# Windowed attention with a depthwise convolution: V stored twice, x's halves without gaps, a new order of rows, image ends and tail

## What was changed

V is evicted into a new tile `V`, which holds the two halves of the last two rows contiguously; `attend` reads it there without a stride. From there ScalarE (`vq_high`) and GpSimd (`vq_low`) copy each half into `vq`, in the fours of windows that the convolution reads. The halves of x lose the 15 elements of padding between windows, so `project_qk` reads one contiguous run of 392, and `project_v` takes 64 columns from the start of a window, the last 15 of them now the next window's in place of the padding. In a row TensorE now runs V's first half, q and k, V's second half, q and k, `attend`, `project_out` of the row before, and the scores. At an image's end the next image's q, k, V and scores of row 0 come ahead of the convolution, which has another order of PSUM banks, and each PSUM bank is waited for by itself. ScalarE evicts 7 of the 16 banks of the convolution in place of 8. In the tail all transposes are issued ahead of all stores, and VectorE makes all its splits ahead of all residuals.

```diff
-        CONVB = (VB, VB + 1, SB, SB + 1, QKB, QKB + 1, VB, SB, OB, OB + 1, QKB, VB + 1, SB + 1, QKB + 1, VB, SB)
+        CONVB = (VB, QKB, VB + 1, QKB + 1, SB, SB + 1, VB, VB + 1, OB, OB + 1, QKB, QKB + 1, SB, SB + 1, OB, OB + 1)
         BEFORE = [max((m for m in range(n) if CONVB[m] == CONVB[n]), default=None) for n in range(BANKS)]
-        FIRST, SECOND = 4, 8
-
-        BY_ACT = (0, 2, 4, 6, 8, 10, 12, 14)
+        LAST = {bank: max(n for n in range(BANKS) if CONVB[n] == bank) for bank in range(8)}
...
-        FIRST, SECOND = 4, 8
-
-        BY_ACT = (0, 2, 4, 6, 8, 10, 12, 14)
+        LAST = {bank: max(n for n in range(BANKS) if CONVB[n] == bank) for bank in range(8)}
+
+        FIRST = 4
+
+        BY_ACT = (0, 2, 4, 6, 8, 10, 12)
...
-        xn = sb("xn", [P, 2, 2, KC, N2, DH], F16)
+        xn = sb("xn", [P, 2, 2, KC, PAD], F16)
         q = sb("q", [P, 2, KC, PAD], F16)
         k = sb("k", [P, 2, KC, ROW], F16)
+        V = sb("V", [P, 2, 2, N2 * CP], F16)
...
         def v_parts(u, r, b):
-            x0, n = (r * N2 + b * WB) // YW, WB // YW
-            return (vq[:, u, x0:x0 + n], ps[:, VB + b].rearrange("p (x y c) -> p x c y", x=n, y=YW))
+            return V[:, u, r % 2, b * BANK:(b + 1) * BANK], ps[:, VB + b]
+
+        def vq_parts(u, r, m):
+
+            return (vq[:, u, r * N2 // YW + m], V[:, u, r % 2, m * BANK:(m + 1) * BANK].rearrange("p (y c) -> p c y", y=YW))
...
             for i in range(B):
-                for r in range(N1):
-                    g = i * N1 + r
-                    if i and r == 0:
+                for r in range(1, N1):
+                    if i and r >= 2:
+                        store(i - 1, r - 2)
+                    if i and r >= 3 and i + 1 < B:
+                        load(i + 1, r - 3)
+                    if i and r == 1:
                         turn_xc(i - 1, 0)
-                        turn_xc(i - 1, 1)
-                    if i and r:
-                        store(i - 1, r - 1)
-                    if i and r >= 2 and i + 1 < B:
-                        load(i + 1, r - 2)
-                    if i >= 2 and r < 2:
-                        load(i, N1 - 2 + r)
-                    if i and 0 < r < N1 - 1:
-                        turn_xc(i - 1, r + 1)
-                    if r:
-                        turn_p(g - 1)
+                    if i:
+                        turn_xc(i - 1, r)
+                    turn_p(i * N1 + r - 1)
                 if i:
+                    store(i - 1, N1 - 2)
                     store(i - 1, N1 - 1)
                 turn_p(i * N1 + N1 - 1)
+                if i and i + 1 < B:
+                    for r in range(N1 - 3, N1):
+                        load(i + 1, r)
...
-            turn_xc(last, 0)
-            turn_xc(last, 1)
             for r in range(N1):
-                if r + 2 < N1:
-                    turn_xc(last, r + 2)
+                turn_xc(last, r)
+            for r in range(N1):
                 store(last, r)
...
-                whole = xf[:].rearrange("p k (j t) -> p k j t", t=T)
-                high, low = (xn[:, u, g % 2, :, :, 0:T] for u in range(2))
-                nc.gpsimd.tensor_tensor(high, whole, ones[:].unsqueeze(2).unsqueeze(3).broadcast_to([P, KC, N2, T]),
+                high, low = (xn[:, u, g % 2, :, 0:ROW] for u in range(2))
+                nc.gpsimd.tensor_tensor(high, xf[:], ones[:].unsqueeze(2).broadcast_to([P, KC, ROW]),
                                         ALU.mult).then_inc(xn_hi, 1)
                 pool.wait_ge(xn_hi, g)
-                nc.gpsimd.tensor_tensor(low, whole, high, ALU.subtract).then_inc(xn_lo, 1)
+                nc.gpsimd.tensor_tensor(low, xf[:], high, ALU.subtract).then_inc(xn_lo, 1)
+
+            def vq_low(i, r):
+                g = i * N1 + r
+                if i:
+                    pool.wait_ge(xc_turned[r % 2], 32 * ((g - N1) // 2 + 1))
+                pool.wait_ge(v_lo, 2 * (g + 1))
+                for m in range(2):
+                    c = nc.gpsimd.tensor_copy(*vq_parts(1, r, m))
+                c.then_inc(vq_lo, 1)
...
-                            m = nc.tensor.matmul(tokens(ps[:, QKB + g % 2, 0:ROW]), wqk[:, u, kc, h * P:(h + 1) * P],
-                                                 xn[:, v, r % 2, kc, :, 0:T], start=(n == 0 and kc == 0),
+                            m = nc.tensor.matmul(ps[:, QKB + g % 2, 0:ROW], wqk[:, u, kc, h * P:(h + 1) * P],
+                                                 xn[:, v, r % 2, kc, 0:ROW], start=(n == 0 and kc == 0),
...
-                                                     xn[:, u, r % 2, kc, j], wv[:, v, kc, e],
+                                                     xn[:, u, r % 2, kc, j * T:j * T + DH], wv[:, v, kc, e],
...
-                                        vq[DH * e:DH * (e + 1), v, x, ob * DH:(ob + 1) * DH, y],
+                                        V[DH * e:DH * (e + 1), v, r % 2, j * CP + ob * DH:j * CP + (ob + 1) * DH],
...
+                        pe.wait_ge(vq_hi, N1 * (i + 1))
+                        pe.wait_ge(vq_lo, N1 * (i + 1))
...
-            project_qk(0, 1, (0, 1))
             for i in range(B):
                 ahead = i + 1 < B
-                if i:
-                    conv_is_read(i - 1)
-                    scores(i * N1)
-                    project_v(i, 0, 0)
-                    project_v(i, 0, 1)
-                    project_qk(i, 1, (0, 1))
-                    project_out(i - 1, 0, OB)
                 for r in range(1, N1):
-                    if r > 1:
-                        project_qk(i, r, (0, 1))
                     project_v(i, r, 0)
+                    project_qk(i, r, (0, 1))
                     if taps_first(i, r) is not None:
                         build_taps(taps_first(i, r), r)
+                    project_v(i, r, 1)
                     project_qk(i, r, (2, 3))
-                    project_v(i, r, 1)
-                    if r == N1 - 1:
-                        scores(i * N1 + r)
                     if r >= 2:
                         attend(i, r - 2)
                     if taps_second(i, r) is not None:
                         build_taps(taps_second(i, r), r)
                     if i:
-                        project_out(i - 1, r, OB if r < 2 else QKB)
-                    if r < N1 - 1:
-                        scores(i * N1 + r)
+                        project_out(i - 1, r - 1, QKB)
+                    scores(i * N1 + r)
+                if i:
+                    project_out(i - 1, N1 - 1, OB)
                 if ahead:
                     project_qk(i + 1, 0, (0, 1))
+                    project_v(i + 1, 0, 0)
+                    project_qk(i + 1, 0, (2, 3))
                 attend(i, N1 - 2)
+                if ahead:
+                    project_v(i + 1, 0, 1)
+                    scores((i + 1) * N1)
                 convolve(i, range(FIRST))
-                if ahead:
-                    project_qk(i + 1, 0, (2, 3))
-                convolve(i, range(FIRST, SECOND))
                 attend(i, N1 - 1)
-                convolve(i, range(SECOND, BANKS))
-            conv_is_read(B - 1)
+                convolve(i, range(FIRST, BANKS))
             for r in range(N1):
                 project_out(B - 1, r, (OB, QKB)[r % 2])
...
             def v_high(i, r, b):
                 g = i * N1 + r
-                if i:
-
-                    act.wait_ge(xc_turned[r % 2], 32 * ((g - N1) // 2 + 1))
+                if g >= 2:
+
+                    act.wait_ge(pv_done, g - 1)
+                    act.wait_ge(vq_hi, g - 1)
+                    act.wait_ge(vq_lo, g - 1)
                 act.wait_ge(v_done, 2 * g + b + 1)
                 nc.scalar.mul(*v_parts(0, r, b), 1.0 / UP).then_inc(v_hi, 1)
+
+            def vq_high(i, r):
+                g = i * N1 + r
+                if i:
+
+                    act.wait_ge(xc_turned[r % 2], 32 * ((g - N1) // 2 + 1))
+                act.wait_ge(v_hi, 2 * (g + 1))
+                for m in range(2):
+                    c = nc.scalar.copy(*vq_parts(0, r, m))
+                c.then_inc(vq_hi, 1)
...
             for r in range(N1):
                 xc_low(B - 1, r)
+            for r in range(N1):
                 residual(B - 1, r, (OB, QKB)[r % 2])
```

More of the change, by code:

```diff
@@ L165, in window_attention_block @@
         v_lo = sem("v_lo")
+        vq_hi = sem("vq_hi")
+        vq_lo = sem("vq_lo")
         s_done = sem("s_done")
@@ L364, in _ @@
                                     pattern=[[-1, P]], channel_multiplier=1).then_inc(ident_ready, 1)
-            nc.gpsimd.memset(xn[:].rearrange("p u b k j t -> p (u b k j) t")[:, :, T:], 0.0).then_inc(pads_zero, 1)
+            nc.gpsimd.memset(xn[:].rearrange("p u b k t -> p (u b k) t")[:, :, ROW:], 0.0).then_inc(pads_zero, 1)
             nc.gpsimd.memset(q[:].rearrange("p u o t -> p (u o) t")[:, :, ROW:], 0.0).then_inc(pads_zero, 1)
@@ L381, in split_xn @@
                 if g >= 2:
-                    pool.wait_ge(v_done, 2 * (g - 1))
```

(188 more changed lines are left out.)

## What the kernel has to compute

```python
x = (x - bn_mean) * g + bn_beta                     # folded batch norm
xw = windows(x)                                     # 64 windows of (256, 7, 7) per image
q, k = split(einsum('oc,bchw->bohw', w_qk, xw))     # 4 heads of 64
v = einsum('oc,bchw->bohw', w_v, xw)
attn = softmax(einsum('bnqd,bnkd->bnqk', q, k) / 8)
x_spa = einsum('bnqk,bnkd->bnqd', attn, vh)
c3, c5, c7 = (depthwise(v, w) for w in (w_conv3, w_conv5, w_conv7))   # inside each window
xc = x_spa * attn_w + c3 * c3_w + c5 * c5_w + c7 * c7_w + v
return shortcut + einsum('oc,bchw->bohw', w_proj, image(xc))
```

## Where the time went without the edit

| | |
|---|---|
| time, median of 3 runs | 618.45 us (614.56 to 629.6) |
| profiled execution: time, span of the slowest core | 617.4 us, 615.4 us |
| TensorE busy in the span | 510.1 us (83%) |
| VectorE, ScalarE, GpSimd busy | 352.6 us (57%), 278.5 us (45%), 303.1 us (49%) |
| the chain that ended last | TensorE 69%, DMA 6%, GpSimd 6%, issue 6%, VectorE 6%, SyncE's queue 3%, ScalarE 3% |
| a row of the third image, 328.53 to 341.79 us | 13.26 us, TensorE busy 13.26, VectorE 8.91, ScalarE 7.43, GpSimd 9.15; granted clock 1.00 |
| the second image's end, 265.00 to 303.40 us | 38.40 us, TensorE busy 28.25; granted clock 0.87 |
| last 90 us, 525 to 615 us | TensorE busy 50.08; granted clock 0.75 |

### Its profile

The page is one execution under the profiler, slowest core; times in us unless marked ns, Lnnn a source line. Parts: engine busy times, 40 slices in busy tenths (PEclk is TensorE's granted clock), DMA queues, the critical chain, the costliest instruction groups (busy, mean ns, idle before and its releaser), DMA issues.

```text
span 615.4 us, 26356 instructions; the slowest of 8 cores (604.9 to 615.4 us)
## 1 busy us (share of the span) xinstructions
PE 510.1 (83%) x12117; PEld 378.7 (62%) x12117; DVE 352.6 (57%) x542; ACT 278.5 (45%) x419; POOL 303.1 (49%) x203
## 2 busy tenths in 40 slices
PE   0878899896699999897799999878799999973453
PEld 0556676686567776676467777567577777761121
DVE  8776777753376666633466667534566666442321
ACT  2766566641475654421566545322575554115000
POOL 8235444443767657424586665426568562257000
PEclk9978998997999999996899999797999999876767
DMA  7914222122389999522699999340699974413669
GB/s 204 289 25 52 38 37 38 37 37 36 54 137 154 132 148 143 106 44 22 93 151 169 161 137 146 67 64 3 126 177 122 119 115 73 68 33 68 120 120 173
DMA packets 229885, 62.15 MB, mean 101 GB/s; under 512 B 225424, under 2 KB 229136, under 8 KB 229520
## 3 DMA queue, kind: packets, MB, share of 16 engines
q1 hardware_dynamic: 229776, 60.47, 61.9%
HBM read 14.05 MB, written 12.85 MB: 44 GB/s over the span
## 4 chain that ended last, share of the span: by engine, by line
PE 69%; DMA 6%; POOL 6%; issue 6%; DVE 6%; SPq 3%; ACT 3%; ACTq 0%; POOLq 0%
PE ps L492 22%; PE ps L548 15%; PE ps L505 13%; PE ps L597 12%; POOL O L408 4%; DMA O<-vc 4%; PE ps L521 4%; SPq L312 3%; DMA PT<-ph 2%; PE ps L578 2%; ACT vc L718 2%; DVE bna L809 2%; DVE O L872 1%; POOL ph L400 1%; PE ps L463 1%
## 5 line engine op out<-in xcount | busy, mean ns | idle before, releaser
L492 PE MATMUL ps<-xn,wqk 128*128 128x392 f16 x768 | 147.0, 341 | 9.6 <-DVE taps L899 4.5
L597 PE MATMUL ps<-O,wp 128*128 128x392 f16 x384 | 85.1, 379 | 40.0 <-DMA O<-vc 39.2
L492 PEld LDWEIGHTS ps<-xn,wqk 128*128 128x128 f16 x768 | 70.3, 98 | 66.4 <-issue 15.0
L548 PE MATMUL ps<-vc,PT 64*64 64x64 f16 x3072 | 98.5, 235 | 13.4 <-DMA PT<-ph 10.7
L548 PEld LDWEIGHTS ps<-vc,PT 64*64 64x64 f16 x3072 | 92.6, 127 | 17.9 <-DMA PT<-ph 11.2
L505 PEld LDWEIGHTS ps<-wv,xn 128*64 128x64 f16 x3072 | 88.0, 110 | 22.2 <-issue 20.1
L393 POOL TENSOR_TENSOR Pn<-Pn,rs 128x784 f32<-128x784 f32 x32 | 48.1, 1502 | 105.6 <-DVE rs L863 105.6
L505 PE MATMUL ps<-wv,xn 128*64 128x128 f16 x3072 | 98.0, 220 | 2.0 <-issue 2.0
L597 PEld LDWEIGHTS ps<-O,wp 128*128 128x128 f16 x384 | 38.6, 107 | 79.3 <-DMA O<-vc 33.7
L872 DVE TENSOR_TENSOR O<-ps,awb 128x512 f32<-128x512 f32 x64 | 41.2, 686 | 74.8 <-PE ps L548 74.8
L686 ACT ACTIVATE k<-ps 128x392 f16<-128x392 f32 x64 | 31.3, 498 | 104.0 <-PE ps L492 103.9
(11 more groups left out here) (66 smaller groups left out, 523.1 us busy)
## 6 DMA issues: line engine op xcount, KB each, us to landing
out_x<-xb SPq DMA_DIRECT2D x64, 196.0 KB, 4.0
xb<-in_x SPq DMA_DIRECT2D x34, 196.0 KB, 5.1
xb<-in_x SPq DMA_DIRECT2D x2, 1568.0 KB, 17.0
xb<-in_x SPq DMA_DIRECT2D x2, 784.0 KB, 11.2
xb<-in_x SPq DMA_DIRECT2D x2, 588.0 KB, 6.7
PT<-ph SPq DMA_TRANSPOSE x64, 4.2
O<-vc SPq DMA_TRANSPOSE x64, 4.2
O<-in_w_qk_t SPq DMA_DIRECT2D x1, 512.0 KB, 5.7
```

Source lines behind the costliest of these rows:

```text
L492: m = nc.tensor.matmul(tokens(ps[:, QKB + g % 2, 0:ROW]), wqk[:, u, kc, h * P:(h + 1) * P], xn[:, v, r % 2, kc, :, 0:T], start=(n == 0 and ...
L548: m = nc.tensor.matmul(ps[DH * e:DH * (e + 1), OB + b, jj * CP + ob * DH:jj * CP + (ob + 1) * DH], PT[DH * e:DH * (e + 1), g % 2, u, j // ...
L597: m = nc.tensor.matmul(tokens(ps[:, bank + ob, 0:ROW]), wp[:, u, e, ob * P:(ob + 1) * P], xc_t(r)[:, v, :, DH * e:DH * e + T], start=(n == ...
```

## On the chip

The kernel now needs 10.2% less time.

| | before | after |
|---|---|---|
| time, median | 618.45 us | 555.42 us (554.03 to 561.89) |
| ratio to before | | 0.8983, 95% interval 0.8883 to 0.9084 |
| span of the slowest core | 615.4 us | 555.0 us |
| TensorE busy / VectorE / ScalarE / GpSimd | 510.1 / 352.6 / 278.5 / 303.1 us | 457.0 / 358.6 / 331.7 / 364.4 us |
| P times V (`attend`), busy | 98.5 us | 56.2 us |

A forecast was written before the change was run, and what follows sets the result against it. TensorE was taken to bound rows of the second to fourth images. Gains of 25 (rows), 10 (first image), 15 (image ends) and perhaps 4 us (tail), together about 50, cut a little for new waits, gave 573 us, 545 to 606 in 8 of 10 cases.

The forecast's parts named there:

- V read without a stride: P times V in each row: a pair of products falls from 63 to about 35 ns, 1.3 us less per row.
- The four gains of the forecast: Later images' rows 25 us, first image's rows 10 us, three inner image ends 15 us, tail perhaps 4 us.
- the gain at the image ends: Three inner image ends: waits of 3.2 and 3.5 us and a slow product find other work ahead, about 5 us each.
- the tail: After the last image: paced by the queue, transposes first leave the sum of issues as it is, perhaps 4 us gained.
- the first image: Its rows gain about as much each as later rows, some more where evictions of taps are hidden: 10 us.
- the gapless x: The 24 q and k products of a row: about 0.2 us shaved off.
- rows near 12 us: Second to fourth images: rows settle near 12 us from 13.26, not much lower, as other engines come close.
- no stall in every row from V's small ring: Feared opposite: V's eviction waits in its two-row ring, TensorE stalls 2 to 3 us every row, clock falls, 650 us.

## Looking back

### Why the prediction was right in direction and range, and which terms were off

**The main cause: V read without a stride.** The forecast was that P times V was slow because of its strided moving operand, and that a pair of products would go from 63 to about 35 ns. It went to 1.71 us / 48 = 36 ns. With the strided read put back alone the 96 products took 3.04 us again, rows took 13.26 us again, and the kernel took 579.0 us against 554.0: the contiguous read is worth 25 us of a fall of about 63 us, the largest part that one run isolates (2.5 us of it are waits for the copies that only that run has). A pair of strided products of 64 columns took as long as a pair of contiguous products of 128 columns in V's projection (63 and 61 ns). The scores, which the forecast set beside them, use all four quarters of the array where P times V uses two, so they alone could not show it.

**The other cause: image ends and tail.** The rest, about 38 us, is there with the strided read too. On the slowest core the time from one image's first convolution product to the next image's, an inner image's period, fell by 12 to 13 us without any change of row time (133.7 to 120.9 and 136.0 to 123.7 us), and the last stretch, from the last image's first convolution product to the end, by 16 us. The last image's period fell by 12 us too, half of it work moved ahead; the time to the first convolution rose by 12.5 us, about half of it the same kind of work. For the tail two runs show which part did it. No run undoes the order of the products, the order of the PSUM banks, the waits bank by bank or ScalarE's share of the convolution one at a time, so which of them shortened the image ends is not shown.

**Luck in the total.** The four gains of the forecast add up to 54 us, it took 45 of them, and about 63 came. That the time lies within 545 to 606 us owes something to misses on both sides: the image ends gave some 7 us more each and the tail 11 more, the first image 8 less, and gaps that the forecast did not have took back some 18.

**Wrong: the gain at the image ends, put at 5 us each.** The step that failed was to count only the two longest waits of an end (3.2 and 3.5 us) and one slow product. From the second image's first convolution product to the third's TensorE's waits add up to 12.4 us before, and to 5.4 us in the changed kernel with the strided read put back, where all the other changes stand; TensorE also ran at a lower clock before: the same products took 123.6 us at a mean granted clock of 0.92 and 118.3 us at 0.99. Twelve products of the output projection, 2.2 us at the full 2.4 GHz, took 3.85 us after a gap of 3.46 us. These changes thus saved 7.0 us of gaps and, less some 0.7 us that the gapless x gives, 4.6 us of slow products.

**Wrong: the tail, put at 4 us.** The step that failed was to say that the queue's issues pace it. After the change the transposes and stores of the tail took 21.75 + 18.43 = 40.2 us to issue, but before it they took from 558.7 to 612.4 us. What held them up was VectorE: it made row 2's split only after row 1's residual, so transpose, projection, residual and the next split formed one chain per pair of rows. VectorE's timeline in the tail before shows the last residual of row 1 and the split behind it:

```profile
569.14 0.57 DVE L893 TENSOR_TENSOR xb<-ps,xb 128x392 f32<-128x392 f32 x1 [0.45 <-PE ps L597]
569.62 1.22 DVE L887 TENSOR_TENSOR vc<-O,vc 128x1024 f16<-128x1024 f32 x1
```

With VectorE's old order put back alone the kernel took 576.0 us and waits of 6.5 us ahead of every second projection came back; with the queue's old order put back alone it took 554.6 us, no change. The measured gain of the last stretch is 15 us (82.2 to 67.0); some 2.5 us of it lie ahead of the first projection (30.2 to 27.7 us), where the convolution was changed too.

**Wrong: the first image, put at 10 us.** The first convolution started at 138.3 us after the change and at 134.5 before. About 6 us of work had been moved ahead of it (V and scores of the next row and half of its q and k: 2.9, 0.9 and 2.1 us), so the first image gained 2 us. The step that failed was to take the gain in TensorE's work for a gain in time where TensorE waits in most rows. With the strided read put back alone the first convolution started at 147.0 us, in rows with new waits for V's eviction (3.3 us in all) and for the copies (2.5 us, which that run alone has). The contiguous read gave back 8.7 us, but from 44 to 138 us TensorE's gaps came to 15.5 us, 7.5 of them "issue", where the kernel before had 9.9 us from 44 to 134 us, most of it waits for taps.

**Wrong in size: the gapless x.** Put at 0.2 us per row, it gave 0.08: twelve products of 392 columns take 2.17 us in place of 2.21, and a row has 24.

**Half right: rows near 12 us, because other engines come close.** Five rows of the third image that follow one another took 11.80, 11.81, 12.55, 12.88 and 11.80 us, 12.2 on average. The two copies cost GpSimd 1.08 us each, as forecast, and ScalarE 1.09 us each, where the forecast had 0.5 us, a price that no run shows. Other engines do come close, but none is the limit of these rows: in the row of 11.81 us TensorE is never idle, while GpSimd, the busiest of the others, works 10.37 us. Over the whole span GpSimd's share of the chain that ended last rose from 6% to 23%. What lengthens the two longer rows is a new kind of gap, "issue", of 0.56 and 0.87 us, which the forecast did not have. TensorE's busy time was 38.9 us less with the contiguous read than with the strided one put back (457.0 against 495.9), but its "issue" gaps were 17.9 us more (28.0 against 10.1), so a little under half of the gain was given back.

**Right: no stall in every row from V's small ring.** The forecast feared that V's eviction, waiting in a ring of two rows, would stall TensorE for 2 to 3 us in every row. That did not come: such waits are at most 1.0 us long and add up to 1.9 us over all of V's projections. From the second image's first convolution product to the third's TensorE waited 0.7 us for V's eviction, and the granted clock was 0.97.

### What to carry to other kernels

When products with few columns take as long as products with twice as many, look at the stride of the moving operand before the array's occupancy; a contiguous copy made by engines with time to spare paid for itself here. Where a kernel is short of work at a stage's end, count every gap there and add the slow products behind each one, and in a tail follow the chain through the engine whose in-order list ties one row to the next rather than adding up a queue's issues. After a gain on TensorE look at what it then waits for: here it was its own instructions.

### What the runs showed of the hardware that was not expected

**TensorE can run out of instructions.** Of the 28 gaps marked "issue" after the change 25 lie inside runs of like products, where there is no semaphore to wait for. In the timeline of TensorE two gaps follow one another in the second image:

```profile
205.27 1.53 PE L531 MATMUL ps<-wv,xn 128*64 128x128 f16 x48 [1.52 <-issue]
206.73 2.17 PE L515 MATMUL ps<-xn,wqk 128*128 128x392 f16 x12
208.83 1.53 PE L531 MATMUL ps<-wv,xn 128*64 128x128 f16 x48
210.30 2.17 PE L515 MATMUL ps<-xn,wqk 128*128 128x392 f16 x12
212.40 1.71 PE L579 MATMUL ps<-V,PT 64*64 64x64 f16 x96
214.03 2.21 PE L630 MATMUL ps<-O,wp 128*128 128x392 f16 x12
216.18 0.96 PE L550 MATMUL ps<-k,q 64*64 64x49 f16 x96
217.07 1.53 PE L531 MATMUL ps<-wv,xn 128*64 128x128 f16 x48
218.54 1.34 PE L515 MATMUL ps<-xn,wqk 128*128 128x392 f16 x7
220.60 0.99 PE L515 MATMUL ps<-xn,wqk 128*128 128x392 f16 x5 [0.73 <-issue]
```

From gap to gap there are 379 products, each with its load of weights: 758 instructions, three times 253. The gap before, at 191.31 us, lies 379 products earlier still. The page's list of DMA queues shows what comes in such portions:

```profile
q8 instruction: 96, 1.57, 1.2%
```

96 packets of 16.4 KB carry the instructions, and 2 x 12,117 products and loads over 96 packets are 252 each. In the same trace every gap but the first at 18 us ends 0.9 to 1.8 us after such a packet has landed, and these 27 gaps lie whole multiples of 251 to 256 listed products and loads apart: TensorE waits there for its next block. The Trainium skill, page "Runtime: NRT & Kernel Launch", section "Instruction fetch mechanics", says that an engine's instructions arrive in 16 KiB blocks of 256 and that crossing a block is mostly hidden; the trace agrees on the block and not on the hiding, with up to 2.2 us for one gap and 28 us in all. That the gaps grew because P times V now uses up its 192 instructions in 1.63 us in place of 2.98, so that a block is done before the next has come, is argued from the run with the strided read put back, where they fell to 10.1 us with nothing else changed but the read and its wait. What delays a block was not measured; it does not take full DMA engines, since 6.3 us of these gaps lie between 44 and 122 us, where the DMA engines were busy 34% of the time.

**The price of a stride of 8 bytes on TensorE.** The strided read of four float16 elements made the products 1.8 times as long (3.04 against 1.71 us). The Trainium skill, page "Advanced Engine Details and Errata", section "SBUF Cachelines", holds that accesses to the same 16-byte line run at full performance and that at least two hits on a line are needed. By that rule this stride, with two of the elements read on each line, would have cost nothing; the measurement decides, and here it cost 1.33 us per row.
